# POOL does the second masking ahead of the addition that forms x1

### Which function is being tuned?

```python
x1  = x + ln(mamba(ln(x)))            # conv, selective scan with 16 states, gate, W_out, residual
xf  = ln(x1)
xm  = mix(xf)                          # three-tap mix along the sequence
h   = xm @ W1[p] + b1[p]               # nine paths p, 32 wide
idx = argmax(tanh(xm @ Wo1 + bo1) @ Wo2 + bo2)
z   = xf + (h of path idx) @ W2[idx] + b2[idx]
out = x1 + ln(ln(z) * gamma + beta)
```

### Which lines change?

In slot 7 of POOL's table the two pieces trade places: the second masking (hm_1, of the chunk three steps back) is issued ahead of the addition x1 = n1 + xres (c1_x1, of the previous chunk). Their instructions and waits are the same.

```diff
@@ PLAN["pool"]
                 ["c2_out"],
                 ["c1_rs", "hm_0"],
                 [],
-                ["c1_x1", "hm_1"],
+                ["hm_1", "c1_x1"],
                 ["hm_2", "rem1"],
                 ["c1_xrs"],
                 ["S"],
```

### What did one profiled run look like?

How to read it: one execution, slowest core, us unless ns; L and a number is a source line. 1 busy time by engine, 2 the same in 40 slices (tenths; PEclk the granted TensorE clock), 3 DMA queues, 4 the chain that set the end, 5 groups by cost and what they waited for, 6 DMA issues and landing times.

```text
span 575.1 us, 6584 instructions
## 1 busy us (share of the span) xinstructions
PE 494.4 (86%) x1555; PEld 237.5 (41%) x1555; DVE 547.5 (95%) x1004; ACT 381.4 (66%) x727; POOL 457.6 (80%) x362
## 2 busy tenths in 40 slices
PE   4868679977896999789998999879998899888892
PEld 3323234433342344354444445344444344344661
DVE  6899999999999999999998999999999999999686
ACT  2986783677448755966677956957677847561573
POOL 6566996789678967699887998799888997978543
PEclk9999999989999999989998999989999899799997
DMA  7342232223122322122231132222222222200001
GB/s 185 83 162 76 75 109 76 72 75 111 74 74 75 109 75 73 39 73 74 74 91 69 67 117 60 66 72 69 75 91 74 69 96 62 70 1 0 21 19 38
DMA packets 30711, 43.02 MB, mean 75 GB/s; under 512 B 5766, under 2 KB 22352, under 8 KB 30672
## 3 DMA queue, kind: packets, MB, share of 16 engines
q1 hardware_dynamic: 29872, 42.33, 22.9%
q10 hardware_dynamic: 800, 0.27, 0.2%
HBM read 40.22 MB, written 2.36 MB: 74 GB/s over the span
## 4 chain that ended last, share of the span: by engine, by line
PE 37%; DVE 23%; issue 18%; ACT 15%; POOL 5%; DMA 1%; DVEq 0%; ACTq 0%; POOLq 0%
PE y_ps L1519 14%; DVE h L1169 13%; PE w_ps L1386 7%; DVE bu_ps L1160 5%; ACT decay L891 5%; PE w_ps L1472 2%; PE w_ps L1451 2%; PE b_ps L1510 2%; PE w_ps L1428 2%; PE y_ps L1444 1%; ACT xr L736 1%; ACT L891 1%; ACT zs L802 1%; DVE st L1067 1%; ACT L796 1%
## 5 line engine op out<-in xcount | busy, mean ns | idle before, releaser
L685 POOL TENSOR_TENSOR prod<-h,csb 128x1024 f32<-128x1024 f32 x128 | 301.1, 2361 | 52.3 <-DVE h L1169 32.7
L1519 PE MATMUL y_ps<-prod,ident 128*128 128x512 f32 x512 | 248.2, 611 | 1.8 <-DVE yg L1103 0.9
L891 ACT ACTIVATE decay<-dt,nega 128x512 f32<-128x512 f32 x256 | 169.0, 714 | 3.8 <-DVE h L1169 3.6
L1519 PEld LDWEIGHTS y_ps<-prod,ident 128*128 128x128 f32 x512 | 100.1, 196 | 90.3 <-issue 83.9
L1160 DVE TENSOR_TENSOR bu_ps<-b_ps,dx 128x512 f32<-128x512 f32 x128 | 86.8, 678 | 3.1 <-PE b_ps L1510 2.1
L1160 DVE TENSOR_TENSOR b_ps<-b_ps,dx 128x512 f32<-128x512 f32 x128 | 88.1, 688 | 0.5 <-POOL dx L627 0.5
L1169 DVE TENSOR_TENSOR_SCAN h<-decay,carry,bu_ps 128x512 f32<-128x512 f32 x64 | 81.3, 1271 | 0.0
L1169 DVE TENSOR_TENSOR_SCAN h<-decay,carry,b_ps 128x512 f32<-128x512 f32 x64 | 80.3, 1254 | 0.0
L1169 DVE TENSOR_TENSOR_SCAN h<-decay,bu_ps 128x512 f32<-128x512 f32 x64 | 77.5, 1211 | 0.5 <-DVE b_ps L1160 0.5
L1169 DVE TENSOR_TENSOR_SCAN h<-decay,b_ps 128x512 f32<-128x512 f32 x64 | 76.5, 1195 | 0.0
L1510 PE MATMUL b_ps<-S,sel 99*128 99x512 bf16 x126 | 49.4, 392 | 28.5 <-DVE h L1169 26.8
(11 more groups left out here) (229 smaller groups left out, 673.8 us busy)
## 6 DMA issues: line engine op xcount, KB each, us to landing
csb<-c_rows SPq DMA_DIRECT2D x64, 512.0 KB, 3.7
xa<-in_L_attn_x_dram SPq DMA_DIRECT2D x8, 256.0 KB, 4.9
xres<-in_L_attn_x_dram SPq DMA_DIRECT2D x8, 256.0 KB, 4.6
out_dram<-ob SPq DMA_DIRECT2D x6, 256.0 KB, 2.3
x<-in_L_attn_x_dram SPq DMA_DIRECT2D x2, 512.0 KB, 5.2
xf<-in_L_attn_x_dram SPq DMA_DIRECT2D x1, 512.0 KB, 7.0
out_dram<-ob SPq DMA_DIRECT2D x4, 128.0 KB, 1.8
win_n<-in_L_attn_W_in_dram ACTq DMA_DIRECT2D x1, 256.0 KB, 4.0
```

Of the source, the lines that this page charges most:

```text
L685: nc.gpsimd.tensor_tensor(prod[:, u % RING, :, :], h[:, u % RING, :, :], cbc, ALU.mult)\
L891: nc.scalar.activation(decay[:, place, i, :], dt[:, par, i, :], ACT.Exp, scale=nega[:, i, u:u + 1]).then_inc(s["decay_ready"], 1)
L1519: last = nc.tensor.matmul(y_ps[i][:, :], ident[:, :], prod[:, u % RING, i, :], start=(u == 0), stop=(u == NS - 1))
```

### How fast was the old version?

| | |
|---|---|
| time, median of 3 runs | 577.19 us (576.88 to 577.6) |
| the profiled execution | 576.78 us, span 575.1 us |
| VectorE (DVE) busy | 547.5 us, 95% |
| PE busy | 494.4 us, 86% |
| GpSimd (POOL) busy | 457.6 us, 80% |
| ScalarE (ACT) busy | 381.4 us, 66% |
| POOL prod, L685 | 301.1 us in 128 instructions |
| POOL masking hm, L670 | 23.3 us in 18 instructions |
| POOL x1, L648 | 8.9 us in 7 instructions, 19.7 us idle before them |

### Faster or slower?

Change in run time: -0.71%.

The changed kernel takes 573.14 us (573.03 to 573.76, 4 runs) against 577.39 us (576.88 to 577.6, 4 runs): a ratio of 0.9929, 95% interval 0.9916 to 0.9943. Its profiled execution took 573.76 us (span 572.0), against 576.78 us before.

A forecast was written before the change was run, and what follows sets the result against it. VectorE, busy 265.11 of 273 us, was taken as the bound. Gaps before x1's statistics (2.0 us) and other waits (1.2 to 2 us) summed to 3.2 to 4 us; before some loss, 577.2 - 3.3 = 573.9 us, range 571.0 to 576.8.

The forecast's parts named there:

- VectorE sets the pace and bounds the gain: From 227 to 500 us VectorE is busy 265.11 of 273 us, so at most 7.9 us can be won there.
- x1 would start where it starts now, at most 0.1 us later: On POOL, the second masking put first fits into the 4.83 us idle time, delaying x1 by at most 0.1 us.
- The strongest way to a slower kernel: Masking ends after n1, holding x1 and VectorE's statistics back 0.3 to 0.5 us four times: 578.8 us; slower, chance 0.07.
- the 1.28 us of the forecast: POOL's work from x1 up to S comes 1.28 us earlier, in four steps, 5.1 us of lead at most.
- The gaps before x1's statistics: VectorE's gaps of 0.98, 1.46, 0 and 0.57 us: the first stays, the others, 2.0 us, go if n1 comes earlier.
- The other gaps: VectorE's waits for b_ps and dx: some 0.3 to 0.5 us less per step, another 1.2 to 2 us.

### Why was the prediction right in sum, and where its terms were off?

**Main cause.** POOL stood idle for 3 to 5 us a step, waiting for n1. Doing the 1.27 us masking in that idle time does not delay x1, and it makes all POOL work behind it come 1.2 us earlier in each of four steps: S, the operand from which PE starts the next chunk's work, and behind it the products that PE adds up and VectorE's operand dx (x1 to S 13.75 us before, 12.53 after). With a useless addition of the same length ahead of rem1, the first subtraction on the way to S, the kernel took 578.76 us, against 573.14 us with the change and 577.39 us before it: the gain was gone while the early masking stayed. With only the third masking put as late as before, and all else left early, it took 570.61 us. So the gain runs through S and POOL's work behind it, and not through the maskings' own consumer, the W2 matmuls.

**How much of it is S alone.** With the useless addition put behind S, the kernel took 574.47 us, which keeps 3.1 us of the gain. But its profiled execution had PE's clock full in all four stretches. The kernel of the old order with PE's waits filled had that too, and against it VectorE was only 0.66 us faster from the first x1 of these steps to the tail (299.70 and 300.36 us). With POOL's work behind S early as well, and the clock again full, VectorE took 297.31 us. At this clock the larger part, 2.39 of 3.05 us, hangs on POOL's lead behind S. These are single executions.

**VectorE sets the pace and bounds the gain.** Right. It was busy for 265.11 of 273 us before and 268.81 after, 3.7 us more work in the same time. In the changed kernel its list of waits has there only the ones for x1, three times (0.98, 0.75 and 0.95 us). So four leads of 1.2 us, 4.9 us in all, need not come out as 4.9 us of time: with PE's clock full they were worth 3.05 us on VectorE. The predicted 573.9 us stands beside 573.14 us.

**"x1 would start where it starts now, at most 0.1 us later."** Right: 1.56 us from the start of n1 to x1, 1.57 us before. The strongest way to a slower kernel, maskings that hold x1 back, did not occur in any step. The lead was 1.2 us a step and not the 1.28 us of the forecast.

**The gaps before x1's statistics, 2.0 us to be won.** This term was far too large: 0.3 us came. In the four steps VectorE waited for x1 for 0.98, 1.46, 0 and 0.57 us before and for 0.98, 0.75, 0.95 and 0 us after, in all 3.0 and 2.7 us. The new wait of 0.95 us follows the one step in which the changed kernel still ran a slow group of matmuls behind S (2.98 us instead of 1.88); with PE's waits filled, and no slow group, it was gone.

**The other gaps, waits for b_ps (the row of B that PE spreads) and for POOL's dx, 1.2 to 2 us.** This term was too small, and made up for the one above: outside the waits for x1 VectorE won about 5.0 of its 5.28 us in the profiled execution. In the changed kernel both waits are gone from VectorE's list except one in the start-up. In the last of the four steps alone a wait for b_ps of 0.65 us became 0. With PE's clock full in both orders these places gave about 2.6 us (3.05 us less 0.4 us at x1). So the sum came out right in part by luck: one term was 1.7 us too high, another at least 0.6 us too low, and some 2 us of clock were in neither.

**The step that was missing: PE's clock.** The prediction took each matmul group at one duration. In the kernel before, one group right behind S ran at the lower clock in three of four steps (3.50, 2.76 and 2.99 us instead of 1.88), in the changed kernel in one (2.98 us). With PE's two long waits filled with useless matmuls, the granted clock was 1.00 there in both orders, and the old order took 574.91 us, the new one 571.26 us. In the profiled executions VectorE took, from the first x1 of the four steps to the tail, 303.84 us in the old order and 298.56 us in the new one, and 300.36 and 297.31 us with the waits filled. So there the clock was worth 3.5 us to the old order and 1.25 us to the new one, and 2.2 of the 5.28 us of gain came by way of it. The medians of the whole kernel give 3.65 us for the order and only 0.6 of 4.25 us for the clock, but they count the tail too: the old order with filled waits took 572.75 to 573.64 us in five runs and 576.18 to 577.44 us in the other five, and the one of the latter that was profiled lost 2.6 us in the tail to the lower clock. The order alone is thus worth between 2 and 3.7 us; how much exactly stays open.

Where the slow group falls is not fixed by the order. With the addition behind S, PE stopped at hm and at S for as long as in the changed kernel (up to 1.0 and 2.05 us), and yet it ran no slow group in the four steps, while the changed kernel ran one. In the first 50 us, where the two kernels are the same, the granted clock was 1.00 before and 0.90 after, and VectorE came out of it 0.9 us later, 0.3 us of it by its first wait for a DMA. The Trainium skill says in "TensorE: Matmul & The Clock Gate", Part 1, that the gate knows only two ratios and that its window runs free of the kernel's start, so that the same kernel differs from run to run. The trace agrees in the spread: the changed kernel ran at 0.965 in its slowest execution (573.76 us) and at 0.970 to 0.973 in the others (573.03 to 573.20 us).

### What carries over to other kernels?

- In an in-order engine, put work that is ready ahead of work that waits, if it fits into the wait. Check it with two rows, when the operand of the moved work is ready (in the kernel before the mask msb, at 303.1 us) and when the waited-for one is (n1, at 304.49 us), and then follow what stands behind both, since the gain lies there (S and the work behind it), not in the moved piece.
- Such a lead is worth what the pacing engine can take of it: 4 x 1.2 us of POOL's lead gave 4.25 us with the clock's help, and 3.65 us by the medians, 3.05 us on VectorE, with the clock full. "Perfetto Trace Analysis" of the Trainium skill, Optimization Strategies, advises to optimise the engines that block an idle matmul engine. The trace agrees in part: POOL blocked PE and its lead paid, but PE's wait for S stayed (8.3 us before, 8.9 after), and the time was won on VectorE.
- Compare variants over a stretch that leaves out what the edit can't reach. Here the start moved by up to 1.2 us and one wait in the tail by 2.6 us from one execution to another, as much as the effects that were looked for.
- A neighbouring swap may turn from worthless to good by the first one: rem1 ahead of the third masking took 2.5 us off the changed kernel and nothing off the one before. In the profiled executions it won 1.16 us in the four steps, where a slow group of matmuls was gone from behind S, and the rest in the start and the tail, which it can't reach; that the swap is worth anything beside the clock is not shown.

### What did the runs show of the hardware that was not expected?

- Useless matmuls in PE's waits made the old kernel 2.7 us faster (577.6 to 574.91 us), with the granted clock 1.00 instead of 0.92 in each of the four stretches. PE had stood idle there for about 2.2 us at hm and in three steps for 2.05 us at S; one group after one of the two then ran at 1.2 instead of 2.4 GHz (3.50 us against 1.88).
- Where the lower clock falls matters. A slow group behind the wait for S cost the step: from x1 to the next x1 steps 3, 5 and 6 of the old order took 66.12, 64.63 and 62.71 us with one, 64.47, 63.01 and 62.19 us with the waits filled. In step 4, where it lay ahead of the wait for S, it cost nothing (64.36 and 64.35 us). The changed kernel with the third masking late ran three of its four stretches at 0.92, all of it ahead of S, and took 297.40 us from the first x1 to the tail, as little as with the clock full (297.31 us).
